# Four layers on eight cores: the first two layers with the loads in pieces, a stack fill by row groups, and fillers in gaps

## The chip, the cores and the metric

The kernel runs on all 8 NeuronCores of one Trainium2 chip. Each core computes one of the 8 batch elements with the same program and there is no traffic between cores. The metric is the device time of the slowest core in microseconds. A profile shows each core's own span, from its first to its last instruction; the time is a little longer than the longest span. TensorE does the matmuls (PE, its weight loads PEld), VectorE is DVE, ScalarE is ACT, GpSimd is POOL, and SyncE (SP) issues most of the loads.

## What is computed

Four layers on x (8 x 128 x 256). The change is in the first two and in the fillers of the last; cut to what matters:

```python
# layer 0: non-local block, no softmax; x, x_2: (128 channels, 256 positions)
g_x, phi_x = conv(g_w, g_b, ctx).T, conv(phi_w, phi_b, ctx)
theta_x = conv(theta_w, theta_b, x).T
y = ((theta_x @ phi_x / 256) @ g_x).T
x = bn(conv(w_w, w_b, y)) + x                # bn with given mean and variance
# layer 1: 16 heads of 8 channels, 256 queries and keys, key mask
q, k, v = Wq @ x + bq, Wk @ ctx + bk, Wv @ ctx + bv
attn = softmax(where(kv_mask, q.T @ k / sqrt(8), -inf))
mean, ex2 = attn @ v, attn @ (v * v)
std = sqrt(relu(ex2 - mean * mean))
x = (masked_instance_norm(x, mask) * std + mean) * mask
# layer 2: transformer block (self attention, cross attention, MLP, three norms)
# layer 3: RWKV block (a recurrence over 128 steps, group norm, channel mix, two norms)
```

## The kernel before

One program with one instruction stream for each engine, written out by hand; engines wait for each other through named semaphores (`pe.wait_ge(kp_ready, 1)`), and each engine works strictly in the order written. Nothing is tiled over batches: a core holds its whole element in SBUF, and all weights are loaded once, in the order of SP's stream.

**Start.** SP loads `fst` (the first layers' inputs side by side; the table `FIRST` gives the order) in two pieces (L311, L313), the columns of biases `col`, the mask `MASK8`, and then waits for `cleared`, which POOL raises after its memset of the whole of BITS (L349). Then it loads the selection matrix `bits` four times (L318), once for each group of 32 partitions, and after that everything that later layers need. ACT loads the bias rows as a broadcast to 128 partitions (L432).

**Layer 0** is a chain: projections phi and g of ctx (L993) with their bias added by DVE (L607), their product (L999), theta (L1002), two more products (L1004, L1010) and X1 (L636), with ACT copying results out of PSUM (L436 to L441). k (L995) and v (L1006) of layer 1 are projected in between.

**Layer 1 at more than bf16.** q and k (128 rows, 16 heads of 8) are each split by DVE into three bf16 parts (`split`, L616 to L620). `stack_fill` (L985) then multiplies the parts with 0/1 matrices over all 128 rows, which puts for every pair of heads 64 rows into a stack: a mask row, rows for the maxima, and the parts in the combinations needed. BITS is zero outside the 32 rows of each group f of four heads. 24 matmuls fill the K stack, 24 the Q stack, in four PSUM banks each; ACT copies them to `KS` and `QS` (L447, L452), and DVE writes the mask rows into KS (L650).

**The head loop.** `scores(h)` (L1038) multiplies the 64-row stacks, DVE takes each row's maximum (L659), POOL splits the maxima of a pair in two bf16 parts in `NMP` (L369, L370), `maxima(m)` (L1055) turns them to rows with an identity matmul, ACT and for three of eight pairs DVE (`DVE_MAX_ROWS`) copy those 8 rows into QS (`max_rows`, L463, L655), `shifted_scores(h)` (L1066) repeats the scores with the maxima subtracted and transposed, ACT exponentiates (L470), and `weighted` (L1080) multiplies with v, v squared and ones. Scores run 6 heads ahead (`AHEAD`). After the loop `means` and `variances` take the sums for `STAT_HEADS`, twelve heads and then four; ACT takes the root (L479). The instance norm's moments of X1 come from three ACT passes with accumulation (L444, L454, L457) and a chain of small POOL operations (L373 to L381).

**Fillers.** `keep_warm(n, bank)` (L977) issues n bf16 matmuls of zeros, 256 columns each, whose result nobody reads. `turn_ln(i)` transposes a norm's output and has fillers ahead.

**Later layers** reuse the memory of BITS for HF, XMX and WS, so those names show as BITS in the profile.

Of the kernel before, what the change touches and what calls it, by code (L numbers as in the profile page):

```python
# [16 lines left out]
P = 128  # L17
NB = 8
C = 128
# [7 lines left out]
DVE_MAX_ROWS = (3, 5, 7)  # L27
# [21 lines left out]
STAT_HEADS = ((0, H1 - G), (H1 - G, H1))  # L49
# [11 lines left out]
STACK_BANK = ((6, 7, 3, 4), (6, 7, 0, 1))  # L61
# [21 lines left out]
for _name, _n in (("ctx", N), ("w_pg", 128), ("wk", 128), ("theta", CI), ("x", N), ("wv", 128), ("ww", 128), ("wq", 128)):  # L83
    FIRST[_name] = (sum(n for _, n in FIRST.values()), _n)
# [3 lines left out]
def four_layers(nc, first, cols, rows, kv_mask, bits, enc, masks, wh, wo, w_ff1, w_ff2, w3, maa_w1, maa_w2, td_w1, td_w2,  # L88
                sel, gather, out):
    with ExitStack() as stack:  # L90
# [34 lines left out]
        STACK = BITS[:, :, :].bitcast(BF16).rearrange("p f (qk r s n) -> p f qk r s n", qk=2, r=2, s=NPART)  # L125
# [5 lines left out]
        def rv(name):  # L131
# [43 lines left out]
        MOM = sb("MOM", [P, 9])  # L175
        XN = sb("XN", [P, N])
# [38 lines left out]
        WS = of_bits[:, 0:2 * 4 * C].rearrange("p (e j c) -> p e j c", e=2, j=4)  # L215
# [89 lines left out]

        block = stack.enter_context(nc.Block())
# [3 lines left out]
        def _(sp):  # L310
            sp.dma_start(fst[:, 0:FIRST["theta"][0]], first[:, 0:FIRST["theta"][0]]).then_inc(ctx_in, 16)  # L311
            sp.dma_start(col[:, :], cols).then_inc(cols_in, 16)
            sp.dma_start(fst[:, FIRST["theta"][0]:NFIRST], first[:, FIRST["theta"][0]:NFIRST]).then_inc(kq_in, 16)  # L313
            sp.dma_start(MASK8[:, :], kv_mask.partition_broadcast(P)).then_inc(mask_in, 16)

            sp.wait_ge(cleared, 2)
            for f in range(G):
                sp.dma_start(BITS[32 * f:32 * f + 32, f, :], bits).then_inc(bits_in, 16)  # L318
# [7 lines left out]
            sp.dma_start(W1[:, :, :], w_ff1).then_inc(ff_in, 16)  # L326
            sp.dma_start(W2[:, :, :], w_ff2).then_inc(ff_in, 16)
            sp.dma_start(MW1[:, :, :], maa_w1.rearrange("(c p) n -> p c n", p=P)).then_inc(mix_in, 16)
            sp.dma_start(MW2[:, :], maa_w2[0:P]).then_inc(mix_in, 16)
            sp.dma_start(MW2B[:, :], maa_w2[P:P + DM]).then_inc(mix_in, 16)  # L330
            sp.dma_start(TW1[:, :, :], td_w1.rearrange("(c p) n -> p c n", p=P)).then_inc(mix_in, 16)
# [94 lines left out]
        def _(act):  # L426
# [1043 lines left out]
```

## Time and profile before

| | |
|---|---|
| median of 2 runs | 131.46 us (131.03 to 131.89) |
| the profiled execution | 131.08 us |
| its longest span (core 2) | 129.3 us |
| spans of the 8 cores | 126.8 to 129.3 us |
| TensorE busy (core 2) | 107.5 us, 83% of the span, 849 instructions |
| VectorE, ScalarE, GpSimd busy | 78.5, 68.9, 26.7 us |
| bytes moved | 9.99 MB |

The profile is that of the slowest core, core 2. Busy time says little on its own here, since fillers count as TensorE work and the modelled ends of matmuls overlap. What sets the end is read from the chain of waits and from the timeline, and the granted clock of TensorE (1.00 is 2.4 GHz, 0.50 is 1.2 GHz) from the windows.

### The profile page before, as it was taken

The page shows a single profiled execution, that of the slowest core. Times are in us where ns is not written, and L with a number is a line of the kernel's source. Part 1 is how long each engine was busy: PE and PEld are TensorE (multiplying, and loading weights), DVE is VectorE, ACT ScalarE, POOL GpSimd, SP SyncE. Part 2 cuts the span into 40 slices and gives each one's busy share as a digit, 9 for nine tenths or more (in the row PEclk, how much of TensorE's full clock was granted, in tenths as well). Part 3 has the DMA queues.
Part 4 walks back from the last instruction along what each step waited for, and adds up shares of the span by engine and source line. Part 5 has one row for each costly group of instructions (what it writes and reads, how often), then busy time and mean ns, then how long its engine had stood idle before and what let it go on. Part 6 is the DMA issues. An engine that isn't in the chain of part 4 may idle for free.

```text
span 129.3 us, 2285 instructions; the slowest of 8 cores (126.8 to 129.3 us)
## 1 busy us (share of the span) xinstructions
PE 107.5 (83%) x849; PEld 73.6 (57%) x849; DVE 78.5 (61%) x200; ACT 68.9 (53%) x191; POOL 26.7 (21%) x48
## 2 busy tenths in 40 slices
PE   7298599899899958979988889999879986499980
PEld 5054375455336747545665647798658973275670
DVE  3065056888836756998559994302739499931732
ACT  4013058799886426697546986673543524040360
POOL 8310400222383230610003300000002069100000
PEclk9965579999999999999999999999999999955899
DMA  3639999999972000000000000000000000000001
GB/s 73 147 95 192 261 312 301 299 316 315 348 275 84 0 0 0 5 0 0 0 0 5 0 0 0 5 0 0 0 0 8 0 5 0 0 0 0 5 0 41
DMA packets 3868, 9.99 MB, mean 77 GB/s; under 512 B 1072, under 2 KB 2192, under 8 KB 3472
## 3 DMA queue, kind: packets, MB, share of 16 engines
q1 hardware_dynamic: 3712, 9.71, 25.4%
q10 hardware_dynamic: 144, 0.13, 0.5%
q8 instruction: 7, 0.11, 0.4%
q14 instruction: 5, 0.04, 0.1%
HBM read 9.71 MB, written 0.13 MB: 76 GB/s over the span
## 4 chain that ended last, share of the span: by engine, by line
PE 49%; DVE 23%; ACT 8%; DMA 7%; issue 5%; POOL 3%; SPq 1%; DVEq 0%; POOLq 0%; ACTq 0%
DMA BITS<-in_bits_dram 7%; PE PS L977 5%; PE PS L985 4%; ACT AREA L514 4%; DVE AREA L875 3%; PE PS L1066 3%; PE PS L1080 3%; PE PS L1249 3%; PE PS L1255 3%; DVE AREA L746 3%; PE PS L1038 2%; DVE NMX L758 2%; POOL BITS L349 2%; PE PS L1193 2%; PE PS L1230 2%
## 5 line engine op out<-in xcount | busy, mean ns | idle before, releaser
L977 PE MATMUL PS<-FILLER 128*128 128x256 bf16 x171 | 25.2, 289 | 1.7 <-POOL FILLER L348 0.9
L977 PEld LDWEIGHTS PS<-FILLER 128*128 128x128 bf16 x171 | 16.8, 104 | 6.2 <-DVE AREA L746 1.5
L514 ACT ACTIVATE AREA<-AREA,NMX 128x128 f32<-128x128 f32 x32 | 12.4, 388 | 2.2 <-DVE NMX L758 2.2
L659 DVE TENSOR_REDUCE NMX<-PS 128x2 f32<-128x512 f32 x16 | 10.4, 689 | 2.0 <-PE PS L1038 2.0
L470 ACT ACTIVATE AREA<-PS 128x512 f32<-128x512 f32 x16 | 9.0, 596 | 1.8 <-PE PS L1066 1.5
L397 POOL TENSOR_TENSOR AREA<-AREA,FILL 128x512 f32<-128x512 f32 x4 | 5.0, 1270 | 21.0 <-DVE AREA L746 21.0
L1216 PE MATMUL PS<-IDENT,AREA 128*128 128x128 f32 x32 | 5.2, 285 | 1.9 <-ACT AREA L514 1.8
L1066 PE MATMUL PS<-QS,KS 64*128 64x256 bf16 x32 | 5.7, 272 | 0.9 <-ACT QS L463 0.9
L875 DVE TENSOR_TENSOR_SCAN AREA<-BITS,AREA 128x512 f32<-128x512 f32 (+1 forms) x5 | 6.4, 1303 | 0.0
L746 DVE SCALAR_TENSOR_TENSOR AREA<-PS,MASKS 128x512 f32<-128x512 f32 x8 | 5.5, 686 | 1.3 <-PE PS L1177 1.2
L408 POOL TENSOR_TENSOR BITS<-BITS,LNX 128x256 f32<-128x256 f32 x1 | 0.7, 727 | 26.7 <-DVE BITS L840 26.7
L985 PE MATMUL PS<-KP,BITS 128*128 128x256 bf16 x24 | 4.2, 346 | 2.1 <-DMA BITS<-in_bits_dram 2.1
L514 ACT ACTIVATION_READ_ACCUMULATOR AREA<-AREA,NMX 128x1 f32 x32 | 6.0, 188 | 0.0
L1038 PE MATMUL PS<-KS,QS 64*128 64x256 bf16 x32 | 5.6, 270 | 0.3 <-ACT QS L452 0.3
L758 DVE TENSOR_REDUCE NMX<-AREA 128x4 f32<-128x512 f32 x8 | 5.5, 683 | 0.5 <-POOL AREA L397 0.5
L497 ACT ACTIVATE LNX<-PS,col 128x128 f32<-128x128 f32 x5 | 2.3, 459 | 6.4 <-PE PS L1142 6.4
L1216 PEld LDWEIGHTS PS<-IDENT,AREA 128*128 128x128 f32 x32 | 3.4, 141 | 4.0 <-ACT AREA L514 4.0
L447 ACT ACTIVATE KS<-PS,col 128x512 bf16<-128x512 f32 x4 | 2.7, 687 | 5.2 <-PE PS L985 5.2
L414 POOL TENSOR_TENSOR AREA<-AREA,R 128x512 f32<-128x512 f32 x2 | 4.2, 2106 | 4.8 <-DVE AREA L875 4.8
L985 PEld LDWEIGHTS PS<-KP,BITS 128*128 128x128 bf16 x24 | 2.9, 124 | 4.0 <-DMA BITS<-in_bits_dram 2.9
L463 ACT ACTIVATE QS<-PS 8x256 bf16<-8x256 f32 x13 | 4.7, 365 | 0.3 <-PE PS L1055 0.3
L369 POOL CAST NMP<-NMX 128x4 bf16<-128x4 f32 x8 | 1.6, 201 | 16.0 <-DVE NMX L659 16.0
(259 smaller groups left out, 239.1 us busy)
## 6 DMA issues: line engine op xcount, KB each, us to landing
W<-in_w_ff_dram SPq DMA_DIRECT2D x2, 1024.0 KB, 18.7
W<-in_w_dram SPq DMA_DIRECT2D x1, 2048.0 KB, 20.0
WH<-in_wh_dram SPq DMA_DIRECT2D x2, 768.0 KB, 12.7
SEL<-in_sel_dram SPq DMA_DIRECT2D x1, 704.0 KB, 18.3
row<-in_rows_dram SPq DMA_DIRECT2D x1, 640.0 KB, 15.2
WO<-in_wo_dram SPq DMA_DIRECT2D x1, 512.0 KB, 15.7
BITS<-in_bits_dram SPq DMA_DIRECT2D x4, 96.0 KB, 6.9
fst<-in_first_dram SPq DMA_DIRECT2D x1, 352.0 KB, 6.6
```

Source lines behind the costliest of these rows:

```text
L397: g.tensor_tensor(SM[:, a, hs, :], SM[:, a, hs, :], FILL[:, a, :].unsqueeze(1).to_broadcast([P, 4, C]), ALU.add).then_inc(sc_filled, 1)
L470: s.activation(PT[:, h, :, :], pair(3 + h % 2), ACT.Exp, scale=float(D1) ** -0.5).then_inc(t_exp, 1)
L514: last = s.activation(SM[:, a, h, :], SM[:, a, h, :], ACT.Exp, bias=NMX2[:, a, h:h + 1], accum_out=RS2[:, a, n:n + 1])
L659: v.tensor_reduce(NMX[:, :, h], pair(h % 3), AX.X, ALU.max, negate=True).then_inc(s_max, 1)
L746: v.scalar_tensor_tensor(out=SM[:, a, 4 * k:4 * k + 4, :], in0=PS[:, 4 * (k % 2):4 * (k % 2) + G, 0:C], scalar=float(D2) ** -0.5, in1=MASK ...
L758: v.tensor_reduce(NMX2[:, a, 4 * k:4 * k + 4], SM[:, a, 4 * k:4 * k + 4, :], AX.X, ALU.max, negate=True).then_inc(sc_nmax, 1)
L875: v.tensor_tensor_scan(columns(ST3), WS[:, e, 0:n, :].rearrange("p j c -> p (j c)"), columns(KV3), 0.0, ALU.mult, ALU.add).then_inc(st_rea ...
L977: mm(pair(bank)[:, 0, :].rearrange("p (r n) -> p r n", r=2), FILLER[:, :], FILLER[:, :].unsqueeze(1).to_broadcast([P, 2, P]), start=True, ...
L985: last = mm(to, STACK[:, f, qk, r, s, :], parts[:, s, :], start=(s == 0), stop=(s == NPART - 1))
L1038: last = mm(PS[:, h % 3, q * N:(q + 1) * N], QS[r:r + ROWS1, m, q * 128:(q + 1) * 128], KS[r:r + ROWS1, m, :], start=True, stop=True)
L1066: last = mm(PS[:, 3 + h % 2, k * N:(k + 1) * N], KS[r:r + ROWS1, m, k * 128:(k + 1) * 128], QS[r:r + ROWS1, m, :], start=True, stop=True)
L1216: last = tr(PS[:, bank, g * C:(g + 1) * C], SM[:, a, 4 * k + g, :], IDENT[:, :])
```

## The change

SP loads `fst` in four pieces in a new order (ctx with w_pg; theta with x; ww with wk; wv with wq). BITS is no longer cleared: all four 32-row groups hold the same 0/1 rows, loaded as a K half and a Q half to 128 partitions, before the mask. HF, XMX and WS move to a tile of their own. `stack_fill` takes one part after the other, for each of four groups a matmul over that group's 32 rows into that group's bank; for K the mask row is added by one-row matmuls from `MSEL` and `MBIAS`, so that DVE's mask copies go; the Q banks are first written with zeros. The parts of K and Q are signalled one by one. The bias rows of phi, g and v are added in PSUM by a one-row matmul with `ONES`; ACT copies PG. One bank of K and half of one bank of Q are copied by DVE instead of ACT. `maxima` first adds the whole QS pair to PSUM, so that one ACT copy of 128 rows replaces the two of 8 rows and DVE's copies. The first pair's maxima are split by DVE instead of POOL. The moments of the instance norm come from DVE's batch-norm statistics inside the loop instead of ACT passes, and MF is made by ACT. `STAT_HEADS` becomes two halves of eight heads. POOL's V2 addition comes after X2B. All late loads share one semaphore with one wait. Fillers change: fewer at the start and in the loop, more between the first scores, before the first norm's transpose, and 26 new ones in layer 3 between the last projection and the group norm. The diff, cut:

```diff
-STAT_HEADS = ((0, H1 - G), (H1 - G, H1))
+STAT_HEADS = ((0, H1 // 2), (H1 // 2, H1))
-STACK_BANK = ((6, 7, 3, 4), (6, 7, 0, 1))
+STACK_BANK = ((2, 3, 4, 6), (0, 1, 6, 7))
+KS_ORDER = (2, 0, 1, 3)
...
@@ block.sync
-            sp.dma_start(fst[:, 0:FIRST["theta"][0]], first[:, 0:FIRST["theta"][0]]).then_inc(ctx_in, 16)
+            first_part("ctx", "w_pg").then_inc(ctx_in, 16)
+            first_part("theta", "x").then_inc(kq_in, 16)
             sp.dma_start(col[:, :], cols).then_inc(cols_in, 16)
-            sp.dma_start(fst[:, FIRST["theta"][0]:NFIRST], first[:, FIRST["theta"][0]:NFIRST]).then_inc(kq_in, 16)
+            first_part("ww", "wk").then_inc(kw_in, 16)
+            first_part("wv", "wq").then_inc(vq_in, 16)
+            each = lambda x: x.unsqueeze(0).to_broadcast([G, G * D1, x.shape[-1]])
+            half_bits = NPART * 2 * P
+            sp.dma_start(BITS[:, half_bits:], each(bits[:, half_bits:])).then_inc(bits_in, 16)
+            sp.dma_start(BITS[:, 0:half_bits], each(bits[:, 0:half_bits])).then_inc(bits_q_in, 16)
             sp.dma_start(MASK8[:, :], kv_mask.partition_broadcast(P)).then_inc(mask_in, 16)
-            sp.wait_ge(cleared, 2)
-            for f in range(G):
-                sp.dma_start(BITS[32 * f:32 * f + 32, f, :], bits).then_inc(bits_in, 16)
...
@@ block.gpsimd
-            g.memset(BITS[:, :, :].bitcast(mybir.dt.uint32), 0).then_inc(cleared, 1)
...
@@ block.scalar
-            act.dma_start(row[:, 0:NROW_A], rows[0:NROW_A].partition_broadcast(P)).then_inc(rows_in, 16)
+            act.dma_start(row[0:1, 0:NROW_A], rows[0:NROW_A].partition_broadcast(1)).then_inc(rows_in, 16)
+            act.dma_start(MROW[0:P:32, :], kv_mask.partition_broadcast(G)).then_inc(mrow_in, 16)
+            s.activation(PG[:, :, :], PS[:, 0, 0:N].rearrange("p (j n) -> p j n", j=2), ACT.Copy).then_inc(pg_ready, 1)
...
+            act.wait_ge(ks_mm, 4)
+            for f in KS_ORDER[0:3]:
+                ks_out(f)
+            act.wait_ge(qs_dve, 1)
+            s.activation(QS[:, 1, :], pair(STACK_BANK[0][0])[:, 1, :], ACT.Identity, bias=cv("mask_row")).then_inc(qs_act, 1)
+            for f in range(1, 4):
+                qs_out(f)
+            s.activation(MF[:, :], MASK8[:, :], ACT.Copy).then_inc(mf_ready, 1)
             def max_rows(m):
                 act.wait_ge(nmt_mm, m + 1)
-                for r in (0,) if m in DVE_MAX_ROWS else (0, ROWS1):
-                    last = s.activation(QS[r:r + ROW_PARTS, m, :], PS[r:r + ROW_PARTS, 5, 0:N], ACT.Copy)
-                last.then_inc(nmt_act, 1)
+                s.activation(QS[:, m, :], half_row(m), ACT.Copy).then_inc(nmt_act, 1)
...
@@ block.vector
+            dve.wait_ge(mrow_in, 16)
+            v.tensor_scalar(MBIAS[:, :], MROW[:, :], -1.0, 1e30, ALU.add, ALU.mult).then_inc(mask_ready, 1)
...
+            dve.wait_ge(k_mm, 1)
+            split(KP, KRES, PS[:, 4, 0:N], cv("bk1"), kp_ready, last=False)
             dve.wait_ge(y_mm, 1)
             v.scalar_tensor_tensor(out=X1[:, :], ...).then_inc(x1_ready, 1)
+            split_rest(KP, KRES, kp_ready)
...
+            dve.wait_ge(qs_mm, 1)
+            v.tensor_scalar(QS[:, 0, :], pair(STACK_BANK[0][0])[:, 0, :], cv("mask_row"), None, ALU.add).then_inc(qs_dve, 1)
             for h in range(H1):
                 dve.wait_ge(s_mm, h + 1)
                 v.tensor_reduce(NMX[:, :, h], pair(h % 3), AX.X, ALU.max, negate=True).then_inc(s_max, 1)
-                if h % 2 and h // 2 - 1 in DVE_MAX_ROWS:
-                    max_rows(h // 2 - 1)
+                if h == 4:
+                    f = KS_ORDER[3]
+                    v.tensor_scalar(KS[:, 2 * f:2 * f + 2, :], pair(STACK_BANK[1][f]), cv("max_rows"), None, ALU.add).then_inc(ks_act, 1)
+                if h == 6:
+                    dve.wait_ge(xm_ready, 1)
+                if h in (6, 8):
+                    i, x = (h - 6) // 2, (MF, XM)[(h - 6) // 2]
+                    v.bn_stats(MST[:, i, :], x[:, :]).then_inc(mom_ready, 1)
...
+            means(0)
             sums_out(3)
-            means(0)
+            variances(0)
             means(1)
-            variances(0)
             variances(1)
...
@@ block.tensor
-            def stack_fill(f, qk, parts, rs=range(2)):
-                for r in rs:
-                    to = PS[:, STACK_BANK[qk][f], r * N:(r + 1) * N]
-                    for s in range(NPART):
-                        last = mm(to, STACK[:, f, qk, r, s, :], parts[:, s, :], start=(s == 0), stop=(s == NPART - 1))
-                return last
+            def stack_fill(qk, parts, r, filled=None, parts_of=range(NPART)):
+                for s in parts_of:
+                    for f in range(G):
+                        fs = slice(32 * f, 32 * f + 32)
+                        last = mm(PS[:, STACK_BANK[qk][f], r * N:(r + 1) * N], STACK[fs, qk, r, s, :], parts[fs, s, :], ...)
...
+                if qk == 1 and s == NPART - 1:
+                    for f in range(G):
+                        fs = slice(32 * f, 32 * f + 1)
+                        last = mm(PS[:, STACK_BANK[1][f], r * N:(r + 1) * N], MSEL[fs, :, :].rearrange("p r n -> p (r n)"), MBIAS[fs, :], ...)
...
-            keep_warm(13, 7)
+            keep_warm(11, 7)
+            pe.wait_ge(rows_in, 16)
+            mm(PS[:, 0, 0:N].rearrange("p (j n) -> p j n", j=2), ONES[:, :], row[0:1, 0:P].unsqueeze(1).to_broadcast([1, 2, P]), ...)
             pe.wait_ge(ctx_in, 16)
...
-            mm(PS[:, 4, 0:N], part_of("wk"), CTX, start=True, stop=True).then_inc(k_mm, 1)
+            keep_warm(2, 7)
             pe.wait_ge(pg_ready, 1)
...
+            pe.wait_ge(kw_in, 16)
             pe.wait_ge(mt_ready, 1)
             mm(PS[0:CI, 1, CI:CI + 128], MT[:, :], part_of("ww")[0:CI], start=True, stop=True).then_inc(at_mm, 1)
+            mm(PS[:, 4, 0:N], part_of("wk"), CTX, start=True, stop=True).then_inc(k_mm, 1)
...
+            stack_fill(1, KP, 0, parts_of=range(2))
             pe.wait_ge(x1_ready, 1)
             mm(PS[:, 5, N:2 * N], part_of("wq"), X1[:, :], start=True, stop=True).then_inc(q_mm, 1)
+            pe.wait_ge(mask_ready, 1)
+            stack_fill(1, KP, 0, parts_of=range(2, 3))
+            stack_fill(1, KP, 1, ks_mm)
+            keep_warm(2, 2)
+            for f in range(3):
+                zeros(STACK_BANK[0][f])
+            pe.wait_ge(ks_act, 1)
+            zeros(STACK_BANK[0][3])
+            pe.wait_ge(bits_q_in, 16)
...
             scores(0)
-            stack_fill(2, 0, QP).then_inc(qs_mm, 1)
             scores(1)
-            stack_fill(3, 0, QP).then_inc(qs_mm, 1)
+            keep_warm(3, 5)
             scores(2)
+            keep_warm(3, 5)
             scores(3)
+            keep_warm(6, 5)
             maxima(0)
...
                 if h < G + 1:
-                    keep_warm(2, 6)
+                    keep_warm(1, 6)
...
-                keep_warm((16, 14, 14, 14, 14)[i], 5)
+                keep_warm((20, 14, 14, 14, 14)[i], 5)
...
             project(half(7, 0), weight3(3), mixed(MIX_G)).then_inc(g3_mm, 1)
+            pe.wait_ge(r3_ready, 1)
+            keep_warm(8, 6)
...
             mm(PS[:, TM_BANK, 0:N], IDENT[:, :], X5D[:, :], start=True, stop=False)
+            keep_warm(8, 6)
             pe.wait_ge(y3_pool, 2)
             gathered(0, range(4, 8)).then_inc(sum_mm, 1)
+            keep_warm(5, 6)
...
             gathered(1, range(0, 2))
+            keep_warm(2, 6)
...
             gathered(1, range(6, 8)).then_inc(sum_mm, 1)
+            keep_warm(3, 6)
             centred(0)
```

## Rows read from the trace of the kernel before

**Rows 1.** All cores: span and mean granted TensorE clock, core 6.
```profile
core 6: 127.3 us, clock 1.000
```

**Rows 2.** Chain of waits of core 2: start us, us, what.
```profile
0.87 2.60 POOL BITS L349
...
4.96 9.43 DMA BITS<-in_bits_dram
...
14.44 2.10 PE PS L985 x9
...
21.09 0.38 PE PS L1038 x2
...
25.92 0.22 PE PS L977 x2
...
39.35 1.04 PE PS L1080 x16
```

**Rows 3.** Timeline of core 2: start us, us, instruction, [idle before <- releaser].
```profile
6.40 0.71 PE L993 MATMUL PS<-fst 128*128 128x128 f32 x4 [2.52 <-DMA fst<-in_first_dram]
...
6.95 0.60 PE L995 MATMUL PS<-fst 128*128 128x256 f32 x2
...
8.26 1.11 PE L1002 MATMUL PS<-fst 128*64 128x256 f32 x2
...
12.40 0.48 DVE L636 SCALAR_TENSOR_TENSOR X<-PS,bn,X0S 128x256 f32<-128x256 f32 x1
...
17.43 0.48 DVE L616 TENSOR_SCALAR QP<-PS,col 128x256 bf16<-128x256 f32 x1 [4.21 <-PE PS L1017]
...
18.79 0.43 DVE L620 TENSOR_TENSOR QP<-QRES,QP 128x256 bf16<-128x256 f32 x1
```

**Rows 4.** Windows of core 2: length, busy PE PEld DVE ACT POOL, PEclk, DMA, GB/s.
```profile
8.00:17.00 9.00, 6.86 (x25) 4.09 (x24) 3.32 (x11) 2.15 (x6) 1.94 (x4) 0.50 0.88 209
```

**Rows 5.** Windows of core 1, same columns.
```profile
11.00:17.00 6.00, 4.51 (x33) 3.35 (x34) 3.75 (x12) 3.09 (x8) 1.53 (x3) 1.00 0.94 265
```

**Rows 6.** The page's DMA issues: KB each, median us to landing.
```profile
row<-in_rows_dram ACTq DMA_DIRECT2D x1, 128.0 KB, 5.9
...
out_dram<-QRES SPq DMA_DIRECT2D x1, 128.0 KB, 1.9
```

**Rows 7.** The page's GB/s, 40 slices of 3.2 us.
```profile
GB/s 73 147 95 192 261 312 301 299 316 315 348 275 84 0 0 0 5 0 0 0 0 5 0 0 0 5 0 0 0 0 8 0 5 0 0 0 0 5 0 41
```

**Rows 8.** Timeline of core 2, weight loads: start us, us for all.
```profile
19.29 1.22 PEld L985 LDWEIGHTS PS<-QP,BITS 128*128 128x128 bf16 x12 [0.25 <-issue]
...
67.03 0.31 PEld L1177 LDWEIGHTS PS<-KT,QT 32*128 32x128 f32 x8 [0.21 <-DVE QT L737]
```

**Rows 9.** Groups by line and form: busy us, mean ns, idle before.
```profile
L659 DVE TENSOR_REDUCE NMX<-PS 128x2 f32<-128x512 f32 x16 | 10.4, 689 | 2.0 <-PE PS L1038 2.0
...
L463 ACT ACTIVATE QS<-PS 8x256 bf16<-8x256 f32 x13 | 4.7, 365 | 0.3 <-PE PS L1055 0.3
...
L447 ACT ACTIVATE KS<-PS,col 128x512 bf16<-128x512 f32 x4 | 2.7, 687 | 5.2 <-PE PS L985 5.2
...
L444 ACT ACTIVATE XJ<-MF 128x256 f32<-128x256 f32 x1 | 0.4, 416 | 1.4 <-DVE MF L627 1.4
```

**Rows 10.** Windows of core 2 in the last layer, columns as rows 4.
```profile
106.00:113.00 7.00, 3.67 (x42) 1.85 (x41) 6.97 (x12) 1.87 (x3) 4.48 (x4) 1.00 0.00 0
...
113.00:121.00 8.00, 7.62 (x32) 5.61 (x32) 2.89 (x12) 1.88 (x7) 0.00 (x0) 0.57 0.00 0
```

**Rows 11.** Timeline of core 2, statistics of the last two norms.
```profile
89.83 0.43 DVE L722 BATCH_NORM_STATS2 BST<-PS 128x6 f32<-128x256 f32 x1
...
119.53 0.43 DVE L722 BATCH_NORM_STATS2 BST<-PS 128x6 f32<-128x256 f32 x1 [1.95 <-PE PS L1369]
```

**Rows 12.** Timeline of core 6, the same two.
```profile
90.20 0.42 DVE L722 BATCH_NORM_STATS2 BST<-PS 128x6 f32<-128x256 f32 x1
...
117.68 0.43 DVE L722 BATCH_NORM_STATS2 BST<-PS 128x6 f32<-128x256 f32 x1 [1.03 <-PE PS L1369]
```

More of the change, by code:

```diff
@@ L82 @@
 FIRST = {}
-for _name, _n in (("ctx", N), ("w_pg", 128), ("wk", 128), ("theta", CI), ("x", N), ("wv", 128), ("ww", 128), ("wq", 128)):
+for _name, _n in (("ctx", N), ("w_pg", 128), ("theta", CI), ("x", N), ("ww", 128), ("wk", 128), ("wv", 128), ("wq", 128)):
     FIRST[_name] = (sum(n for _, n in FIRST.values()), _n)
@@ L402, in _ @@
             g.tensor_tensor(X2B[:, :], X2[:, :], rv("b_ao"), ALU.add).then_inc(biased, 1)
+            pool.wait_ge(cleared, 2)
+            pool.wait_ge(ve_ready, 1)
+            for par in range(2):
+                pair_of = lambda x: x.rearrange("p (h r d) -> p h r d", r=2, d=D2)[:, :, par, :]
+                to = V2[:, 1, :, par * D2:(par + 1) * D2].rearrange("p (h r) d -> p h r d", r=2)[:, :, par, :]
+                last = g.tensor_tensor(to, pair_of(VE[:, :]), pair_of(rv("bv_cross")), ALU.add)
+            last.then_inc(v2_ready, 1)
             pool.wait_ge(fill_ready, 1)
@@ L472, in _ @@
                     max_rows(h // 2 + 1)
-            s.activation(cell_act[:, 1:2], eps[:, :], ACT.Sqrt)
             for i, hs in enumerate(STAT_HEADS):
@@ L1010, in _ @@
             mm(PS[:, 5, 0:N], AT[:, :], TH[:, :], start=True, stop=True).then_inc(y_mm, 1)
-            pe.wait_ge(bits_in, 16 * G)
-            pe.wait_ge(kp_ready, 1)
-            stack_fill(0, 1, KP).then_inc(ks_mm, 1)
-            stack_fill(1, 1, KP, range(1))
+            mm(PS[:, 3, 0:N].rearrange("p (j n) -> p j n", j=2), ONES[:, :], row[0:1, P:2 * P].unsqueeze(1).to_broadcast([1, 2, P]),
+               start=True, stop=False, skip_group_check=True)
+            pe.wait_ge(vq_in, 16)
+            for j in range(2):
+                last = mm(PS[:, 3, j * 128:(j + 1) * 128], CTX[:, j * 128:(j + 1) * 128], part_of("wv"), start=False, stop=True,
+                          skip_group_check=True)
@@ new lines, in _ @@
+            zeros(STACK_BANK[0][3])
+            pe.wait_ge(bits_q_in, 16)
+            pe.wait_ge(qp_ready, 1)
+            for r in range(2):
+                stack_fill(0, QP, r, parts_of=range(1))
+            pe.wait_ge(qp_ready, 3)
+            for r in range(2):
+                stack_fill(0, QP, r, parts_of=range(1, 2))
+            keep_warm(2, 5)
+            pe.wait_ge(qp_ready, 4)
+            stack_fill(0, QP, 0, parts_of=range(2, 3))
+            stack_fill(0, QP, 1, qs_mm, range(2, 3))
```

249 lines of the change are left out of this document (132 added, 117 removed).

## The prediction, made before the changed kernel was run

> **What bounds the kernel now.** I read the core list first, then the chain of waits, then the timeline of the first 21 us, then the granted clock by stretch. The profiled core is core 2, the slowest, with a span of 129.3 us; that execution took 131.08 us, so 1.8 us lie around the span, and the median of the two runs shown is 131.46, 0.4 above it. My sum is made against 131.08. Core 6 has a mean granted clock of 1.000 and is 2 us shorter [rows 1], so the clock is worth something, but not everything.
>
> The chain [rows 2] begins not with the inputs but with a memset: POOL clears BITS for 2.60 us, only then does SP issue the four BITS loads, and the last lands at 14.4 us, 9.43 us after its issue. The K stack fill starts at 14.44, and the first scores only at 21.09: a sixth of the span is over before attention begins. The timeline [rows 3] shows that this wait isn't the only floor: the first matmul starts at 6.40 (the context's landing), and X1 is written from 12.40 to 12.88. Core 2 thus loses about 2 us to BITS, TensorE's idle time ahead of 14.44.
>
> From 8 to 17 us core 2's granted clock is 0.50, the 1.2 GHz level [rows 4]. Core 1 is at 2.4 GHz from 11 us on [rows 5]. Before it fell, TensorE had stood still for 2.5 us ahead of the first matmul [rows 3].
>
> **The change, step by step.** *First load.* The first piece is ctx and w_pg alone, 384 columns or 197 KB, where it was 256 KB; the 128 KB row broadcast that flew beside it [rows 6] becomes a 1 KB row. Bounds for the landing: 1.9 us after the issue at 0.7, as the 128 KB store at the end, which flies alone [rows 6], and the old 6.4. The bytes that fly until then about halve, but later pieces still share the engines, so I take 4.9 for the first matmul. theta and x (164 KB) follow at once, then ww with wk, and wv with wq; in the first 6.5 us the core now moves 73 and 147 GB/s in its two slices [rows 7], some 0.7 MB, and all five pieces are that much. BITS needs no memset any more, because each 32-row group holds its own copy of the same rows; SP issues it at about 3 us as two halves over all 128 partitions. I put its K half at 9 us and its Q half at 10.5, both before they are needed.
>
> *The chain to X1.* The four-record projection 0.71 [rows 3], the eviction on ACT instead of DVE 0.42 (as L444 [rows 9]), the product and its copy as before: the AT product starts near 7.7. New: the k projection stands ahead of y. At half clock k and y each cost what theta's does, 1.11 [rows 3], so y ends near 10.5. v no longer stands ahead of y, which pays most of that back. DVE takes the first three splitting steps of K from 9.4 to 10.75 (three quarters of the 1.79 us that Q's four take, 17.43 to 19.22 [rows 3]), so X1 waits for DVE, not for y: 10.8 to 11.3. Before: 12.88.
>
> *TensorE then* does v's bias row and v. The bias row, a matmul over one row, is not in the trace: at least a filler's 0.11, at most theta's 1.11; I take 1.0 at half clock, and 1.1 for v. Then 8 of the 24 row-group matmuls, and q at 13.0 to 14.05.
>
> *Row-group stack fill.* Before, 48 matmuls over 128 rows; twelve of their weight loads take 1.22 us at full clock, 0.10 each [rows 8]. After, 24 matmuls over 32 rows for K, 8 mask rows, 24 for Q: 56, in four row groups and four banks. The nearest row is the second layer's 32-row loads: eight in 0.31 us, 0.04 each [rows 8]. Those are float32 with 128 columns, so the price is not certain: 0.03 (four at once, a filler's 0.11 by four) to 0.10 (nothing saved). I take 0.04, the nearest row. The Trainium skill, *TensorE: Matmul & The Clock Gate*, section on LDWEIGHTS, says the reverse: the load time goes with the columns, and a 32x128 load takes as long as a 128x128 one. The rows of the second layer disagree with it. By it all 56 would cost 5.6 us instead of 2.2, and the sum would be 127.9.
>
> With full clock from 14 on: K's last 24 end at 15.05; ACT evicts three of the four banks at 0.69 each (L447 [rows 9]), 15.1 to 17.15, the fourth goes to DVE later; the four zeroing matmuls lie under the Q split (14.1 to 15.9) and the first eviction; Q's 24 end at 17.2; DVE evicts half a bank, 0.48 as L616 [rows 3]; first scores at 17.7. The mask copies of DVE are gone, their work is the 8 mask rows. **Gain to the first scores: 21.09 - 17.7 = 3.4 us.**
>
> *How far the clock moves that.* Full clock throughout, the same steps with theta, k, q at 0.60 (the row of L995 [rows 3]) and y and v shortened likewise, gives first scores at 14.8. Half clock as long as on core 2, to 17.5, gives 19.4. I take the middle between cores 1 and 2, back at 14, because TensorE's idle gap before the first matmul shrinks from 2.5 to about 1 us and fillers sit in the gaps, but the slowest of eight cores sets the time.
>
> *Attention.* In the loop ACT loses 5 of 13 evictions of 8 x 256, each 0.365 [rows 9], 1.8 us, and DVE three alike; an eviction of 128 x 256 costs little more, 0.42 (L444). Added: eight TensorE matmuls of 256 bf16 columns, a filler's 0.11 each [rows 2], less five fillers; on DVE the first pair's maxima 0.4, a K eviction 0.69, two BN statistics at 0.43 [rows 11], small sums, 2.4 us in all. DVE's sixteen maxima of 0.689 [rows 9] with that take 13.4 us, as long as now with waits, and hold the chain in the first half. From the first scores to the last weighted sums it is now 40.39 - 21.09 = 19.3 us [rows 2]; ACT leaves the chain, TensorE and DVE stay, so I take 0.6 of the 1.8. The tail (means of the first eight heads before the last sums) saves one reciprocal and two products, 0.4. Bounds 0 and 2. **Gain 1.0.** If XM on POOL came late, DVE would stand before the BN statistics and with it the next maxima; by this sum XM is ready two heads earlier.
>
> *Layers two and three.* One wait for all ten late loads costs nothing: the bulk has landed by 42 us [rows 7], and the wait is in the MLP, behind both attentions of that layer. Four more fillers before the first norm's transpose lie where TensorE waits for that norm; without that cover they would cost 0.43 us.
>
> *Last layer.* 26 new fillers between 106 and 113 us. TensorE is busy there 3.67 of 7 us, and after it the granted clock falls to 0.57 for 113 to 121 [rows 10]. From one norm to the next core 2 needs 119.53 - 89.83 = 29.7 us [rows 11], core 6, never halved, 117.68 - 90.20 = 27.5 [rows 12]: 2.2 us. The fillers add 26 x 0.11 = 2.8 us, so 6.5 of 7 busy. Each group lies in a wait for POOL or DVE; the one before the second gather can hold it 0.5 us, but that result is used 2 us later. **Gain 2.2**, bounds 0 (or -0.5, if a group is on the chain) and 2.2.
>
> **Sum:** 131.1 - 3.4 - 1.0 - 2.2 = 124.5 us.
>
> **Rivals.** *Full clock in the whole early stage*: first scores at 14.8, gain 6.3 instead of 3.4, 121.6 us. For it: the shorter idle gap, the fillers. Against: all eight cores must hold it.
>
> *Half clock as long as now*: first scores at 19.4, gain 1.7, 126.2 us. For it: TensorE's waits for ACT and DVE in the early chain remain. Against: the same fillers.
>
> *The late clock falls all the same*: 124.5 + 2.2 = 126.7 us. Against: core 6 kept it with no new filler.
>
> *Narrow loads are no shorter*: 0.10 for each of 56 matmuls, 0.06 more than taken, 3.4 us: 127.9 us. Against: the 0.04 of the second layer [rows 8]. It is what the LDWEIGHTS rule cited above would make.
>
> *The row groups run one after another at half clock* (the other side): 256 columns at 1.2 GHz, 0.21 us each instead of 0.04: 56 x 0.17 = 9.5 us, 134 us, slower than before. It decides from 0.12 us more for each, 6.6 / 56. Against: the same rows.
>
> *A small load late*: DVE waits for the 4-row mask load ahead of the batch norm and K's split, TensorE for the bias row ahead of everything. If they land 5.9 us after issue, as the old row [rows 6], the first matmul is at 6.6 and 1.7 us of the gain go: 126.2 us.
>
> **How the numbers follow.** Forecast case 0.44; full early clock 0.20; half clock as long as now 0.16; late clock falls 0.06; small load late 0.05; narrow loads no shorter 0.05; one after another at half clock 0.02; other 0.02. The likeliest is 124.5. The range goes from 121.2 (full clock, first load 0.4 us sooner) to 127.2 (half clock as long as now and nothing won in attention: 131.1 - 1.7 - 2.2); it leaves out the last three of these. The forecast case's own range is 123.3 to 125.8. Faster by over 2% (below 128.8; about what a measurement of this kernel can tell from no change): 0.93; within 2%: 0.05; slower: 0.02.
>
> **What would show it.** First matmul at 4.9 us and no wait for BITS in the chain; X1 at 11.3, after K's split; stack-fill loads of 32 rows at 0.04 us; first scores at 17.7; the granted clock of 8 to 14 us, which sorts the first three cases; 18.7 us from first scores to last weighted sums; 27.5 us between the last two norms at a granted clock of 1.00. Wrong would be a chain through the small loads, row groups at 0.1 us or more, or fillers on the chain of the last layer.

## The result, and the profile after

The changed kernel takes 127.15 us (median of 11 runs, 126.9 to 127.45) against 130.95 (10 runs of the kernel before): a ratio of 0.970, 95% interval 0.967 to 0.973, faster by 3.8 us. The forecast was 124.5, its range 121.2 to 127.2: right in sign and inside the range, at its upper edge. Medians here and below are of all runs of a kernel, ratios and their intervals leave out the runs in which a whole die was slower or the time lay over 1.5% above the kernel's fastest. The profiled execution took 127.1 us, 1.8 of them around the span as before.

Spans of the fastest and the slowest core:

```profile
core 0: 120.2 us, clock 1.000
core 1: 125.3 us, clock 1.000
```

Five microseconds lie between two cores that run the same program, at the same recorded clock; before, the cores were 2.5 us apart. The timelines tell where they part. First core 1 (start us, us, instruction):

```profile
8.32 1.22 PE L1058 MATMUL PS<-fst 128*128 128x256 f32 x2
9.47 1.22 PE L1061 MATMUL PS<-TH,AT 64*128 64x256 f32 x2
10.62 1.22 PE L1062 MATMUL PS<-row,ONES 1*128 1x256 f32 x2
...
16.41 1.91 PE L1016 MATMUL PS<-FILLER 128*128 128x512 bf16 x4
18.26 1.04 PE L1024 MATMUL PS<-QP,BITS 32*128 32x256 bf16 x16
...
20.80 0.40 PE L1116 MATMUL PS<-KS,QS 64*128 64x256 bf16 x4
```

and core 0, the same instructions:

```profile
8.32 0.70 PE L1058 MATMUL PS<-fst 128*128 128x256 f32 x2
8.95 0.70 PE L1061 MATMUL PS<-TH,AT 64*128 64x256 f32 x2
9.58 0.69 PE L1062 MATMUL PS<-row,ONES 1*128 1x256 f32 x2
...
12.90 1.10 PE L1016 MATMUL PS<-FILLER 128*128 128x512 bf16 x4
13.94 0.62 PE L1024 MATMUL PS<-QP,BITS 32*128 32x256 bf16 x16
...
15.78 0.40 PE L1116 MATMUL PS<-KS,QS 64*128 64x256 bf16 x4
```

Up to 8.3 us both run alike, k (L1058) starts at 8.32 on both. From there core 1 needs 1.22 us where core 0 needs 0.70: core 1 is at 1.2 GHz, core 0 at 2.4. The first scores (L1116) come at 15.78 on core 0 and at 20.80 on core 1, and those 5 us are the whole difference of the spans. The zeros (L1016) alone are 1.91 against 1.10, and Q's fill stands behind them although Q's last part was ready at 16.5.

Here the recorded clock misleads. Windows of core 1, 8 to 18 us (length, busy PE, PEld, DVE, ACT, POOL, then PEclk, DMA share and GB/s):

```profile
8.00:13.00 5.00, 5.00 (x16) 2.51 (x18) 2.07 (x6) 0.62 (x2) 0.00 (x0) 1.00 0.90 223
13.00:18.00 5.00, 5.00 (x40) 2.02 (x40) 2.11 (x5) 1.79 (x3) 0.85 (x2) 1.00 1.00 301
```

PEclk says 1.00 where the matmuls run at half speed, and TensorE is busy all the time. In these profiles the record shows a fall only after a first rise (core 6 in e6 below); a core that starts at half clock and has not risen yet stands as 1.00. Only the durations tell its level. The Trainium skill, *TensorE: Matmul & The Clock Gate*, Part 1, says that the half clock is the default state, which activity lifts, and that recorded clock events are not to be trusted alone. The rows agree that a core begins at half clock and that the record alone misleads. Activity alone didn't settle when it was lifted: core 1 was busy with hardly a gap from 0.93 us on and still at half clock in Q's fill at 18.26, core 0 was at full clock from 8.32.

The rest of the program, by the five statistics of the norms on core 1:

```profile
43.55 0.43 DVE L756 BATCH_NORM_STATS2 BST<-X 128x6 f32<-128x256 f32 x1
61.19 0.43 DVE L756 BATCH_NORM_STATS2 BST<-PS 128x6 f32<-128x256 f32 x1 [0.79 <-PE PS L1310]
...
88.26 0.42 DVE L756 BATCH_NORM_STATS2 BST<-PS 128x6 f32<-128x256 f32 x1
115.69 0.43 DVE L756 BATCH_NORM_STATS2 BST<-PS 128x6 f32<-128x256 f32 x1 [1.02 <-PE PS L1452]
```

From the last but one norm to the last it is 27.43 us, before 29.70 [rows 11]. The last layer's windows, which answer to [rows 10] (PE alone):

```profile
106.00:113.00 7.00, 6.76 (x68) 1.00 0.02 4
113.00:121.00 8.00, 6.83 (x45) 1.00 0.00 0
```

The first two norms of the kernel before, core 2:

```profile
45.34 0.43 DVE L722 BATCH_NORM_STATS2 BST<-X 128x6 f32<-128x256 f32 x1
...
62.80 0.43 DVE L722 BATCH_NORM_STATS2 BST<-PS 128x6 f32<-128x256 f32 x1 [0.79 <-PE PS L1230]
```

The slowest cores' stages, before [rows 2, 11] against after: first scores 21.09, 20.80 (gain 0.3); from there to the end of the last weighted sums 19.3, 18.17 (1.1); on to the first norm 4.95, 4.58 (0.4); first to second norm 17.46, 17.64 (-0.2); last layer (from the last but one norm to the last) 29.70, 27.43 (2.3). The sum, 3.9, and 0.1 at the end, is the 4.0 us between the spans.

### The profile page after: what moved, and what is told of

Its sections match the earlier page's. It is cut to its first block, busy times and chain, and to the rows that moved or that the text cites. A ratio compares the mean times of both kernels' runs of the same rounds, so it can differ in the third digit from the quotient of the medians.

```text
span 125.3 us, 2415 instructions; the slowest of 8 cores (120.2 to 125.3 us)
## 1 busy us (share of the span) xinstructions
PE 112.5 (90%) x917; PEld 74.6 (60%) x917; DVE 77.6 (62%) x206; ACT 65.9 (53%) x181; POOL 23.6 (19%) x45
## 4 chain that ended last, share of the span: by engine, by line
PE 61%; DVE 23%; ACT 8%; issue 4%; POOL 1%; DVEq 0%; POOLq 0%
PE PS L1011 7%; ACT AREA L539 5%; PE PS L1144 4%; DVE AREA L909 4%; PE PS L1158 4%; PE PS L1329 3%; PE PS L1335 3%; DVE AREA L780 3%; PE PS L1116 2%; PE PS L999 2%; PE PS L1024 2%; DVE XH L761 2%; DVE NMX L792 2%; PE PS L1310 2%; PE PS L1234 2%
## 5 line engine op out<-in xcount | busy, mean ns | idle before, releaser
L1011 PE MATMUL PS<-FILLER 128*128 128x256 bf16 x215 | 31.9, 285 | 1.6 <-POOL FILLER L367 0.9
L1011 PEld LDWEIGHTS PS<-FILLER 128*128 128x128 bf16 x215 | 20.3, 101 | 8.5 <-issue 2.9
L408 POOL TENSOR_TENSOR AREA<-AREA,FILL 128x512 f32<-128x512 f32 x4 | 5.0, 1273 | 20.5 <-DVE AREA L780 20.5
L909 DVE TENSOR_TENSOR_SCAN AREA<-WORK,AREA 128x512 f32<-128x512 f32 (+1 forms) x5 | 6.4, 1307 | 0.0
L467 ACT ACTIVATE KS<-PS,col 128x512 bf16<-128x512 f32 x3 | 1.8, 688 | 7.5 <-PE PS L1031 7.5
L426 POOL TENSOR_TENSOR WORK<-WORK,LNX 128x256 f32<-128x256 f32 x1 | 0.7, 727 | 26.8 <-DVE WORK L874 26.8
L1116 PE MATMUL PS<-KS,QS 64*128 64x256 bf16 x32 | 5.0, 271 | 0.1
L999 PE MATMUL PS<-WORK,W 128*128 128x128 f32 x32 | 4.2, 278 | 0.8 <-DVE WORK L879 0.8
L1158 PE MATMUL PS<-AREA,VV 128*32 128x256 f32 x64 | 4.9, 390 | 0.0
L1257 PE MATMUL PS<-KT,QT 32*128 32x128 f32 x64 | 4.0, 320 | 0.6 <-ACT QT L528 0.4
## 6 DMA issues: line engine op xcount, KB each, us to landing
W<-in_w_dram SPq DMA_DIRECT2D x1, 2048.0 KB, 18.5
```

Of the source, the lines that this page charges most:

```text
L909: v.tensor_tensor_scan(columns(ST3), WS[:, e, 0:n, :].rearrange("p j c -> p (j c)"), columns(KV3), 0.0, ALU.mult, ALU.add).then_inc(st_rea ...
L999: last = mm(to[:, e, :], w(c, e), src(c), start=(c == 0), stop=(c == 1))
L1011: mm(pair(bank)[:, 0, :].rearrange("p (r n) -> p r n", r=2), FILLER[:, :], FILLER[:, :].unsqueeze(1).to_broadcast([P, 2, P]), start=True, ...
L1116: last = mm(PS[:, h % 3, q * N:(q + 1) * N], QS[r:r + ROWS1, m, q * 128:(q + 1) * 128], KS[r:r + ROWS1, m, :], start=True, stop=True)
L1158: last = mm(PS[32 * i:32 * i + 32, 6 + j % 2, (j // 2) * N:(j // 2 + 1) * N], VV[:, k, VC * h:VC * h + 32], PT[:, h, k, :], start=(k == 0) ...
```

## Experiments

In what follows "full" and "half" mean a matmul's duration at 2.4 and 1.2 GHz. The first scores of all eight cores tell most:

| run | median us | first scores, earliest and latest core |
|---|---|---|
| changed kernel | 127.15 | 15.7, 20.8 |
| e1, no zeros | 128.59 | 15.1, 19.8 |
| e2, 4 fillers at the start | 126.33 | 14.3, 20.5 |
| e5, 30 fillers at the start | 123.77 | 16.3, 17.5 |
| e6, no bias matmuls | 124.57 | 13.9, 17.4 |
| e8, bias over 128 rows | 121.32 | 14.2, 15.4 |
| e9, e8 and 8 fillers in a wait | 121.87 | 14.4, 15.5 |
| e10, e5 without zeros | 123.45 | 15.8, 17.1 |
| e11, e8 without zeros | 121.07 | 13.7, 14.8 |
| e12, e11 with 7 fillers at the start | 127.92 | 14.7, 19.1 |

The runs come from four chips: e1 to e4 from one, e5 to e7, e8 to e10, and e11 with e12 from three others. The kernel before took 131.0, 131.0, 130.8 and 131.3 us there, so a few tenths of a microsecond between runs of different chips say nothing.

**e1: without the zeros.**

```diff
-            for f in range(3):
-                zeros(STACK_BANK[0][f])
             pe.wait_ge(ks_act, 1)
-            zeros(STACK_BANK[0][3])
...   (Q: start=(s == 0); row block 0 filled whole, then row block 1)
```

> The changed kernel with the four zero matmuls taken out: the first part of each Q region starts its accumulation itself, and the two row blocks of a bank are filled one after the other. Theory A (the Q stack's fill is bound by TensorE's queue while TensorE is at half clock: Q's parts were done at 16.5 us on core 1, but the zeros ran from 16.4 to 18.3 and the Q fill stood behind them): first scores on the half-clock cores come 1.0 to 1.8 us earlier (20.8 to about 19.3), the time falls to 125.5 to 126.3 us, and cores that are already at full clock there gain less (their zeros take 1.1). Theory B (Q's parts, split on DVE, set the fill, the zeros lie in a wait): first scores stay within 0.3 us, 127.1 us.

The scores came 1.0 us earlier, as theory A has it, and yet the time rose to 128.59 (ratio to the kernel before 0.981, 0.977 to 0.985). Core 4 shows why:

```profile
19.81 0.61 PE L1111 MATMUL PS<-KS,QS 64*128 64x256 bf16 x4
...
22.40 0.60 PE L1111 MATMUL PS<-KS,QS 64*128 64x256 bf16 x2
...
25.39 0.58 PE L1139 MATMUL PS<-QS,KS 64*128 64x256 bf16 x2
```

Its scores are still at half speed (0.60 a pair, on core 0 of the changed kernel 0.39), to 26 us; its last weighted sums end at 40.47, 1.5 later than on core 1 of the changed kernel. Neither theory had that: with the zeros, useless as work, every core was at full speed by about 20 us, so they had helped to bring the clock back. How, the runs don't show.

**e2: 4 instead of 11 fillers at the start** (`keep_warm(4, 7)`).

> The changed kernel with 4 instead of 11 fillers at the start. In the changed kernel the fillers end at 3.4 us on every core and the one-row bias matmul and the first phi/g matmul follow without a wait, so the load may have landed earlier. Theory A (the fillers and the bias matmul hold up the first projection): the first phi/g matmul moves from 4.54 to between 3.0 and 4.2 us and everything up to the first scores by as much; 126 to 126.8 us. Theory B (the load sets the first projection, the fillers only cover it): first matmul at 4.5, 127.1 us. Theory C (these fillers are what brings the clock back at 8.3 us on cores 0 and 3): the matmuls become full-speed later on those cores; the slowest cores, which are at half clock until 18 us anyway, lose nothing or up to 1 us.

126.33 us (ratio 0.963, 0.958 to 0.969), 0.8 better by the medians, though the intervals overlap. The first phi/g matmul moved from 4.54 to 3.2 to 4.0 us: theory A, the fillers and the bias matmul had held it up. Cores still rise anywhere between 6.8 and 19.8 us, so C's part, that fewer fillers delay the clock, can't be read from it.

**e3: without the fillers around Q's fill** (`keep_warm(2, 2)`, `(2, 5)`, `(3, 5)` removed).

> The changed kernel without the 2+2+3 fillers between the K fill and the first scores. On core 1 they take 0.4 + 0.54 + 0.5 us of TensorE's queue at 16.0, 19.2 and 20.2 us, the last three beside the Q eviction. Theory A (TensorE's queue bounds this stretch): first scores 0.8 to 1.2 us earlier on the half-clock cores, 126.0 to 126.4 us. Theory B (they hold up the clock, or they lie in waits): same or slower, 127.0 to 128.5 us, with scores matmuls at half speed (0.2 us a 256-column matmul in place of 0.1) after 21 us.

Inconclusive in time: four runs between 126.15 and 132.93 us. The profiled one has both theories in it: first scores on the latest core 0.9 earlier (19.87), and on that core half-speed scores to 27 us and last sums at 40.8 instead of 38.97.

**e4: the last layer's fillers alone**, put into the kernel before.

```diff
+            pe.wait_ge(r3_ready, 1)
+            keep_warm(8, 6)
...
+            keep_warm(8, 6)      (and 5, 2, 3 at the gathers, as in the change)
```

> The kernel before with nothing but the 26 fillers of the last layer. Theory A (they hold the granted clock at 1.00 from 106 us on, and that is 2.2 of the change's 3.8 us): norm to last norm 27.4 us in place of 29.7, granted clock 1.00 there, 128.5 to 129.0 us. Theory B (the late clock is set by what the earlier layers spent, or by the statistics moved elsewhere): the clock falls as before, 130.5 to 131.5 us.

128.92 us (ratio 0.987, 0.979 to 0.995): these 26 fillers are 2.1 of the 3.8 us by the medians, 0.7 to 2.7 by the interval. Its core 7, the last two norms and the windows:

```profile
88.71 0.42 DVE L722 BATCH_NORM_STATS2 BST<-PS 128x6 f32<-128x256 f32 x1
116.19 0.43 DVE L722 BATCH_NORM_STATS2 BST<-PS 128x6 f32<-128x256 f32 x1 [1.02 <-PE PS L1375]
```

```profile
106.00:113.00 7.00, 6.45 (x66) 1.00 0.00 0
113.00:121.00 8.00, 6.83 (x46) 1.00 0.01 2
```

27.48 us, at a granted clock of 1.00, which the record gives for all eight cores from 100 to 121 us: theory A.

**e5: 30 fillers at the start** (`keep_warm(30, 7)`).

> The changed kernel with 30 instead of 11 fillers at the start (some 4.3 us more of them at half clock), so that TensorE does nothing but dense bf16 matmuls until about 7.7 us and the fp32 projections follow. Theory A (what TensorE does decides when its clock comes back, and dense bf16 matmuls bring it back where the stretch of fp32 and one-row matmuls from 3.4 to 13 us does not): every core is at full speed by about 10 us, the way from the first phi/g matmul to the first scores shrinks from 16.3 us (core 1) to 9.5 to 11, the slowest core's first scores come at 18.5 to 20 and the time is 124.5 to 126.5 us. Theory B (the clock comes back at a time of its own, or only the fixed sequence up to the scores matters): the slowest core still does all projections at half clock and the time grows by the 4.3 us put in front, 130 to 131.5 us.

Nineteen more matmuls that compute nothing made the kernel 3.4 us faster: 123.77 (ratio 0.944, 0.940 to 0.948). Every core is at full speed before the projections begin; core 4, the last of them:

```profile
0.93 6.33 PE L1011 MATMUL PS<-FILLER 128*128 128x256 bf16 x30 [0.93 <-POOL FILLER L367]
7.19 0.69 PE L1040 MATMUL PS<-row,ONES 1*128 1x256 f32 x2
7.82 0.71 PE L1045 MATMUL PS<-fst 128*128 128x128 f32 x4
```

The first phi/g matmul is 3.3 us later than on core 1 of the changed kernel, and the first scores are 3.3 us earlier (17.53): 9.7 us from one to the other instead of 16.3. Theory A; B would have lost some 3 to 4 us. The one-row bias matmul still runs, now behind the rise (0.69 us on core 4), and no core falls for it.

**e6: without the two one-row bias matmuls** (the results lack the biases of phi, g and v).

> The changed kernel without the two one-row bias matmuls (phi/g and v have no bias in it). They take 1.15 us of TensorE's queue each at half clock, at 3.4 and 10.6 us on core 1. Theory A (from the start to the first scores TensorE's queue at half clock is what bounds, every matmul counts): first scores on the slowest core 1.8 to 2.3 us earlier, 124.8 to 125.5 us. Theory B (loads, DVE's splits and evictions bound it): 0 to 0.5 us. Theory C (less matmul work also means that the clock comes back no earlier in time, so that it comes back later in the program): first scores earlier, but half-speed scores behind them give it back, 126.5 to 127.5 us.

124.57 us (0.949, 0.944 to 0.954), 0.2 below the time that theory A forecast, and by another way. In the profile the clock came back by 7.2 us on all eight cores, not at 8 to 20, and seven have their first scores by 14.8. Core 6 lost it again:

```profile
5.07 0.45 PE L1049 MATMUL PS<-PG 128*64 128x64 f32 x4
5.35 0.60 PE L1052 MATMUL PS<-fst 128*64 128x256 f32 x2
7.35 0.43 PE L1055 MATMUL PS<-fst,MT 64*64 64x128 f32 x2 [1.41 <-DMA fst<-in_first_dram]
7.71 0.76 PE L1056 MATMUL PS<-fst 128*128 128x256 f32 x2
8.40 1.22 PE L1059 MATMUL PS<-TH,AT 64*128 64x256 f32 x2
```

It had waited 1.41 us for a load. The record shows this fall, since the clock had risen before, but not the half clock of its first 5 us (length, busy PE, PEclk, DMA share, GB/s):

```profile
0.00:8.00 8.00, 5.57 (x26) 1.00 0.56 111
8.00:15.00 7.00, 7.00 (x46) 0.52 0.79 211
```

**e7: POOL's order undone** (V2's addition ahead of X2B).

> The changed kernel with POOL's addition to V2 put ahead of X2B again. In the changed kernel XH of the first norm takes 0.60 us beside V2's addition and X2's last addition 0.42; in the kernel before it was 0.41 and 0.64. Theory A (a vector operation is slowed by 0.2 us by whichever POOL addition runs beside it, so the change of order only moved the cost): X2's last addition back to 0.6, XH back to 0.41, the stretch from the last weighted sums to the second norm the same within 0.1 us. Theory B (the new order is what costs the 0.18 us between the first two norms, and nothing is given back): norm to norm 17.45 instead of 17.64 and the time before it unchanged.

126.48 us in the only run. Its core 7:

```profile
42.17 0.64 DVE L751 TENSOR_TENSOR X<-XN,X 128x256 f32<-128x256 f32 x1
...
44.06 0.41 DVE L761 TENSOR_SCALAR XH<-X,BMV,RSD 128x256 f32<-128x256 f32 x1
```

X2 back to 0.64, XH back to 0.41; from the last weighted sums to the second norm 22.24 us, in the changed kernel 22.22. Theory A: the order only moves 0.2 us from one DVE operation to another.

**e8: the bias matmuls over 128 rows.**

```diff
-        ONES = sb("ONES", [1, P])
+        ONES = sb("ONES", [P, P])
...
+            v.memset(row[:, 0:NROW_A], 0.0).then_inc(const_ready, 1)
+            v.memset(ONES[:, :], 0.0).then_inc(const_ready, 1)
...
-            v.memset(ONES[:, :], 1.0)
+            v.memset(ONES[0:1, :], 1.0)
...
-ONES[:, :], row[0:1, 0:P].unsqueeze(1).to_broadcast([1, 2, P])
+ONES[:, :], row[:, 0:P].unsqueeze(1).to_broadcast([P, 2, P])
```

> The changed kernel with the two one-row bias matmuls made over 128 rows: row 0 of ONES is one and the rest zero, the rows below the bias are zeroed on DVE ahead of the load, so the same two matmuls with the same columns give the same sums with all rows of the array in use. Nothing leaves TensorE's queue. Theory A (the one-row matmuls, not the 2.3 us they take, are why the clock came back so late: without them it came back by 5 to 8 us on all eight cores): most cores are at full speed by 9 us, first scores at 15 to 17 us there, the time 124 to 125.5 us, a little above the 124.57 without them as they still take 0.6 to 1.2 us each. Theory B (what counted was the shorter queue, or the one-row operand has no part in it): rises at 8, 15 and 18 us or later as in the changed kernel, 126.8 to 127.4 us.

121.32 us (ratio 0.923, 0.917 to 0.930): 5.8 better than the changed kernel, beyond both theories. With the two matmuls still in the queue it is also 3.3 better than e6 without them, but that is e6's late cores: the spans of those that kept the clock, 118.4 to 119.3 us in its profile, are like the ones here. Core 1:

```profile
3.25 0.96 PE L1044 MATMUL PS<-row,ONES 128*128 128x256 f32 x2
4.04 0.61 PE L1049 MATMUL PS<-fst 128*128 128x128 f32 x4
...
6.87 0.70 PE L1062 MATMUL PS<-fst 128*128 128x256 f32 x2
...
8.12 0.70 PE L1066 MATMUL PS<-row,ONES 128*128 128x256 f32 x2
```

All eight cores are at full speed by 7.1 us and stay there to their last matmul. In all four runs all eight spans lie between 118.6 and 119.9. The fillers ahead of the bias matmul are the same, and it starts at the same time (3.25 to 3.49 us, 3.39 in the changed kernel). So what delayed the clock in the changed kernel was the bias matmul with one row, not its 1.2 us of queue. It was the first of the two: the second starts only behind the rise, on core 1 at 8.12 us.

**e9: e8 and 8 fillers behind the theta matmul.**

> The same with 8 more fillers behind the theta matmul, where TensorE waits for the load of ww and wk: on core 6 of the kernel without the bias matmuls the clock had come back at 5.1 us, TensorE then waited from 5.95 to 7.35, and from 8 us on it ran at half clock again to 15 us, which set that run's time. Theory A (that wait is what lets the clock fall): no core falls back, all cores have first scores at 15 to 17 us, and the slowest is 1.5 to 3 us better than in the run without these fillers, if there a core had fallen: 122 to 123.5 us. Theory B (the fall has another cause): some core still runs the projections at half clock, and the fillers add 0.3 to 0.9 us: 124.5 to 126 us.

121.87 us (0.928, 0.922 to 0.935; three runs from 121.81 to 121.93, one of 128.32). In the profile no core falls back, but none did in e8 either: the wide bias matmuls had already cured what I meant to cure, and the fillers cost about half a microsecond. Whether that wait causes the fall seen in e6 stays open.

**e10: 30 fillers at the start and no zeros.**

> The changed kernel with 30 fillers at the start (123.77 us by itself) and also without the four zero matmuls, which without the fillers had cost 1.5 us though the first scores came 1.0 us earlier. Theory A (the zeros were worth having only as work that brings the clock back; with the clock back before the projections they are plain cost, 1.1 us at full clock, of which Q's split hides a part): 0.4 to 1.0 us faster, 122.8 to 123.4 us. Theory B (interleaving the row blocks, which the zeros make possible, is worth it by itself): 123.8 to 124.5 us.

123.45 us (0.940, 0.935 to 0.946), 0.3 better than e5 by the medians, a little less than theory A's least; the intervals overlap and the chips differ, so it isn't told apart. The latest first scores come 0.4 us earlier. So the cut that cost 1.4 us in e1 costs nothing once the clock is back, and gains little: Q's fill then waits for ACT's first K eviction, with TensorE idle for 0.59 us ahead of it.

**e11 and e12: e8 without zeros, then also with 7 instead of 11 fillers at the start.**

> The 128-row bias kernel (121.32 us) without the four zero matmuls. Theory A (zeros are plain cost once the clock is back, 0.3 us as with the long start): 120.8 to 121.2 us. Theory B (without them the clock falls again ahead of the scores): a core with half-speed scores, 122 us or more.

> The same without the zeros and with 7 instead of 11 fillers at the start. With the fillers the 128-row bias matmul starts at 3.25 to 3.49 us; the loads then let it start up to 0.7 us earlier. Theory A (the wide bias matmuls and the projections bring the clock back by themselves): 120.2 to 120.9 us. Theory B (the fillers at the start are needed, and the gap that they leave or the shorter stretch delays the return on some core): 122 to 126 us and runs that differ by more than 1 us.

e11: 121.07 us (0.922, 0.918 to 0.926; one of its four runs took 123.52), the lowest time of all these kernels, 6.1 below the changed kernel, though not told apart from e8: theory A. e12: 127.92 (0.975, 0.970 to 0.979), all gone again, theory B and beyond its range. Its core 1:

```profile
0.93 1.67 PE L1015 MATMUL PS<-FILLER 128*128 128x256 bf16 x7 [0.93 <-POOL FILLER L367]
3.33 1.19 PE L1044 MATMUL PS<-row,ONES 128*128 128x256 f32 x2 [0.73 <-DMA row<-in_rows_dram]
...
7.93 1.22 PE L1062 MATMUL PS<-fst 128*128 128x256 f32 x2
...
21.73 0.60 PE L1115 MATMUL PS<-KS,QS 64*128 64x256 bf16 x2
```

The bias load lands at 3.3 us, so the four fillers saved no time; they left 0.73 us of idle instead, and five of the eight cores were still at half speed at 14.8 us, this one past 22. So 128 rows alone don't bring the clock back early; behind 11 fillers they did. Whether the missing fillers or the gap undid it, this run doesn't separate.

## Why the prediction was half right

*The failed step* is "full clock from 14 on", taken as "the middle between cores 1 and 2", and with it "first scores at 17.7, gain 3.4 us": they came at 20.80, gain 0.3. The 3.1 us missing there, less 0.5 won elsewhere, are the 2.6 between forecast and time. Two readings behind that step were wrong. I read a recorded clock of 1.00 as full speed, on core 6 even as "never halved" [rows 1]; its matmuls in the kernel before took half-clock durations from the first. This is its projection of k, which takes 0.60 us on core 2 [rows 3]:

```profile
8.27 1.06 PE L995 MATMUL PS<-fst 128*128 128x256 f32 x2
```

And I argued that the clock would come back earlier because idle time shrinks and fillers sit in the gaps. TensorE did become busy nearly without a gap from 0.9 us on, and on four of eight cores the clock still came back only at 18 to 20 us. A one-row bias matmul had been put behind the fillers, and e8 shows that this is what cost it: the same matmul over 128 rows behind the same 11 fillers, and all cores rise by 7.1 us. Why one row has this effect stays open.

That 127.15 still lies in the range is luck. The upper end, 127.2, was worked out for half clock as long as now with nothing won in attention; in fact half clock cost 1.4 us more than that case has (first scores at 20.8 instead of 19.4), and attention with its tail won 1.5.

*The rival "half clock as long as now"* was the right mechanism, too small: it gave first scores at 19.4 and 126.2 us. It lacks that at half clock TensorE's queue sets the pace, not loads or splits: the zeros, which I laid "under the Q split", ran from 16.4 to 18.3 with Q's fill behind them, and two bias rows of 1.15 us were in the queue, one priced.

*The rival "full clock in the whole early stage"* gave first scores at 14.8 and 121.6 us. That is nearly e8: 14.2 to 15.4 and 121.3. Its price was close, its condition was not met by the change as made.

*Loads and X1*: the first projection was forecast for 4.9 us and started at 4.54, X1 was forecast from 10.8 to 11.3 and written from 10.83 to 11.31 on core 1, behind K's split as forecast, and no BITS is in the chain. The 4.9 was met for another reason than the one given: the first projection was bound not by the load but by fillers and the bias row (e2).

*Row groups*: taken as 0.04 us each. Q's sixteen take 0.54 us on core 0 (13.94 to 14.48), 0.034 each, and 0.97 on core 1, 0.06 each at half clock. Right at full clock. Core 1's weight loads up to 22 us, grouped by form, show that the rule of the Trainium skill (*TensorE: Matmul & The Clock Gate*, LDWEIGHTS) and these rows agree better than I put it (mean ns of one load behind the busy time of all):

```profile
L1011 PEld LDWEIGHTS PS<-FILLER 128*128 128x128 bf16 x26 | 2.7, 123 | 3.1 <-issue 1.5 <-POOL FILLER L367 0.9
...
L1024 PEld LDWEIGHTS PS<-KP,BITS 32*128 32x128 bf16 x24 | 0.7, 124 | 1.1 <-issue 0.9
```

One 32-row load takes as long as one of 128 rows, as that rule says (124 and 123 ns), but the loads of four row groups overlap, 24 in 0.7 us; so the 127.9 us that I hung on it did not follow. The second layer's 0.04 [rows 8] was such an overlap too: each of its loads takes 182 ns.

*Attention*: 0.6 to the last sums and 0.4 in the tail forecast; 1.1 and 0.4 measured, within the bounds. The parts of it were not run apart. *First to second norm*: forecast unchanged, 0.2 lost, since XH (0.60 instead of 0.41) now runs beside POOL's V2 addition; X2's last addition, which ran beside it before, has won the same (e7).

*Last layer*: forecast 2.2 and 27.5 us, measured 2.3 and 27.43, and 2.1 alone by the medians (e4).

## What to carry to other kernels

Read TensorE's clock at the start of a kernel from the durations of one matmul form on every core, not from the recorded clock, and compare the fastest and the slowest core: if the same matmul takes nearly twice as long on one of them, the slowest core's first stage is clock, not work. Work that brings the clock back can be worth more than it costs (19 empty matmuls gained 3.4 us here), and a useful matmul over one row ahead of the rise can cost more than the time it takes (5.8 us between one row and 128, with 1.15 us of queue). An edit that shortens TensorE's queue in such a stage has to be judged with the clock settled: the same cut of the zeros lost 1.4 us before and nothing after (by the medians it gained 0.3, which isn't told apart).

## What the runs showed that I had not expected

The moment of the rise differs from core to core and run to run in the same program: in the changed kernel's profile 8.3 us on two cores, about 15.7 on two, 18.5 to 20 on four. The slowest of eight sets the time, so a stage whose rise is a matter of chance is paid nearly at its worst. A small edit flips it: four fillers fewer, 0.85 us of work, cost 6.9 us between e11 and e12. And a DVE operation beside POOL's V2 addition takes 0.2 us longer: 0.42 becomes 0.64 us for X2's last addition and 0.41 becomes 0.60 for XH.
